# Attention rebuilt in an adaLN block: both batches' tiles by turns, scores copied to SBUF with their maximum, one exponential per tile and head, values product in fp32

**Trace summary.** How to read it: one execution, slowest core, us unless ns; L and a number is a source line. 1 busy time by engine, 2 the same in 40 slices (tenths; PEclk the granted TensorE clock), 3 DMA queues, 4 the chain that set the end, 5 groups by cost and what they waited for, 6 DMA issues and landing times.

```text
span 1864.0 us, 26868 instructions
## 1 busy us (share of the span) xinstructions
PE 1741.3 (93%) x8530; PEld 1457.1 (78%) x8530; DVE 1291.2 (69%) x2360; ACT 1041.9 (56%) x2056; POOL 968.8 (52%) x1615
## 2 busy tenths in 40 slices
PE   5789956899959999999999999999999999999998
PEld 4679845688848888888888888888888888888886
DVE  3778756788776666666666667876666666666676
ACT  2567634677555555555555555655555555555553
POOL 4332115322462554848375485936566484846653
PEclk7999978999979999999999999999999999999999
DMA  4000000000030211112121211122221111211101
GB/s 117 24 18 24 16 14 12 24 18 13 9 63 19 50 35 35 46 30 58 22 52 34 35 46 28 41 57 79 87 72 34 35 46 34 57 23 46 35 12 57
DMA packets 92013, 72.57 MB, mean 39 GB/s; under 512 B 10976, under 2 KB 90080, under 8 KB 91872
## 3 DMA queue, kind: packets, MB, share of 16 engines
q1 hardware_dynamic: 91872, 70.85, 15.1%
HBM read 62.32 MB, written 8.52 MB: 38 GB/s over the span
## 4 chain that ended last, share of the span: by engine, by line
PE 69%; DVE 1%; issue 1%; ACT 0%; DVEq 0%; ACTq 0%
PE score_ps L1122 11%; PE score_ps L1124 11%; PE score_ps L1123 11%; PE tr_ps L1159 6%; PE tr_ps L1157 6%; PE tr_ps L1158 6%; PE o_ps L1157 3%; PE o_ps L1159 3%; PE m_ps L1157 3%; PE o_ps L1158 3%; PE m_ps L1158 3%; PE m_ps L1159 3%; PE score_ps L1169 0%; DVE h_lo L1333 0%; DVE y_sb L1356 0%
## 5 line engine op out<-in xcount | busy, mean ns | idle before, releaser
L1264 ACT ACTIVATE g_sb<-c_sb,b_cols 128x512 f32<-128x512 f32 x384 | 276.2, 719 | 401.7 <-DVE c_sb L1434 296.4
L1333 DVE TENSOR_TENSOR h_lo<-g_sb,h_hi 128x512 fp32r<-128x512 f32 x512 | 390.3, 783 | 101.3 <-ACT h_hi L1268 101.3
L1122 PE MATMUL score_ps<-t_hi,w_hi 128*128 128x512 f32 x896 | 352.5, 393 | 9.7 <-DVE t_lo L1322 3.1
L1124 PE MATMUL score_ps<-t_hi,w_lo 128*128 128x512 f32 x896 | 349.8, 390 | 0.0
L1123 PE MATMUL score_ps<-t_lo,w_hi 128*128 128x512 f32 x896 | 349.8, 390 | 0.0
L1509 POOL TENSOR_TENSOR h2f<-h2f,y_sb 128x256 f32<-128x256 f32 x216 | 201.6, 968 | 284.8 <-DVE y_sb L1356 284.8
L1268 ACT ACTIVATE h_hi<-c_sb,b_cols 128x512 fp32r<-128x512 f32 x384 | 272.1, 709 | 0.0
L1122 PEld LDWEIGHTS score_ps<-t_hi,w_hi 128*128 128x128 f32 x896 | 168.8, 188 | 49.4 <-ACT p_u L1294 5.0
L1159 PE MATMUL tr_ps<-h_lo,w_both 128*128 128x512 f32 x512 | 199.3, 389 | 0.0
L1157 PE MATMUL tr_ps<-h_hi,w_both 128*128 128x512 f32 x512 | 199.2, 389 | 0.0
L1158 PE MATMUL tr_ps<-h_hi,w_both 128*128 128x512 f32 x512 | 199.2, 389 | 0.0
(11 more groups left out here) (194 smaller groups left out, 4043.6 us busy)
## 6 DMA issues: line engine op xcount, KB each, us to landing
w_raw<-w_dram SPq DMA_DIRECT2D x128, 256.0 KB, 3.0
g_rows<-gates_scratch SPq DMA_DIRECT2D x32, 512.0 KB, 8.7
x_sb<-x_dram SPq DMA_DIRECT2D x32, 128.0 KB, 2.2
x_scratch<-x_sb SPq DMA_DIRECT2D x32, 128.0 KB, 1.7
t_sums<-x_scratch SPq DMA_DIRECT2D x4, 512.0 KB, 3.5
out_dram<-t_sums SPq DMA_DIRECT2D x4, 512.0 KB, 3.3
h2f<-x_scratch SPq DMA_DIRECT2D x4, 512.0 KB, 3.7
probs_even<-wmod_dram SPq DMA_DIRECT2D x4, 256.0 KB, 4.1
```

The lines of the kernel that those rows point to most:

```text
L1122: nc.tensor.matmul(bank, hi, t_hi[p][:, b_, :], start=start, stop=False, skip_group_check=True)
L1124: nc.tensor.matmul(bank, lo, t_hi[p][:, b_, :], start=False, stop=stop, skip_group_check=True).then_inc(pe_prod, 1)
L1264: nc.scalar.activation(g_sb[:, m % 2, :], source, ACT.Gelu_apprx_tanh, bias=bias).then_inc(act_g, 1)
L1333: nc.vector.tensor_tensor(h_lo[:, m % RING, :], g_sb[:, m % 2, :], h_hi[:, m % RING, :].bitcast(F32), ALU.subtract).then_inc(dve_lo, 1)
```

**Timings so far.**

| what | value |
|---|---|
| time, median of 3 | 1868.62 us |
| profiled execution: own time, span | 1865.78 us, 1864.0 us |
| busy over the span | PE 93%, DVE 69%, ACT 56%, POOL 52% |
| attention, batch 0 and batch 1 | about 0 to 260 us and 260 to 515 us |
| blocks of the values product (first product, L561) in 60:120, 120:180, 180:240, 240:300 us | 25, 38, 51, 19 |
| the same in 300:360, 360:420, 420:480, 480:510 us | 21, 34, 48, 33 |
| PE busy in 500:510, 510:520, 520:530, 530:540 us | 8.72, 2.46, 3.27, 6.14 us |
| expert stage | about 530 us to the end, PE busy at nearly every moment |

**Reference program.**

```python
x = L0_attn_x                                        # (2, 2048, 256)
mod = (_silu(L0_c) @ L0_wmod).reshape(B, 6, 1, -1)
sa, ca, ga, sb, cb, gb = (mod[:, i] for i in range(6))
ga = sign(ga) * jnp.maximum(jnp.abs(ga), 0.25)       # gb the same
h = _layernorm(x, axis=-1) * (1 + ca) + sa
k = apply_rope(h @ Wk.T); v = h @ Wv.T
q = apply_rope(jnp.einsum('btd,hkd->bhtk', h, Wq))   # 2 heads
scores = jnp.where(causal, jnp.einsum('bhtk,bsk->bhts', q, k) * scale, -jnp.inf)
out = jnp.einsum('bhts,bsk->bhtk', softmax(scores), v)
x = x + ga * (out.transpose(0, 2, 1, 3).reshape(B, T, 256) @ Wo.T)
h = _layernorm(x, axis=-1) * (1 + cb) + sb
# gates: softmax over 8 experts, less a threshold, renormalised
g = jax.nn.gelu(jnp.einsum('td,edf->etf', h, W1) + b1[:, None, :])
x = x + gb * einsum('te,etd->td', w, einsum('etf,efd->etd', g, W2) + b2[:, None, :])
```

**Patch.** The two batches' tiles form one sequence of 32: batch 0's tiles 0 to 7, then batch 1's tile t and batch 0's tile 8 + t by turns, then batch 1's tiles 8 to 15; one static order covers it, with no wait between batches, and each batch has its own keys and values. The scores use two PSUM banks instead of four: VectorE copies each chunk, negated, to SBUF and reduces it to its extreme in the same instruction, and this frees the bank. One exponential per tile and head then runs in place over all keys; the scale is folded into the query weights. The values product and the output projection are plain fp32 products (one where there were three), so VectorE's subtractions for the low parts of the probabilities and of the attention output go. The transposes have three banks, the projections two. The normalised tiles are made by GpSimd, with the first norm's modulation as rows; the low parts of the projection's input move to VectorE, and the gate logits are made for eight tiles at once. Shown below are the sequence, the buffers and the new form of the main stages, with some of the lines they replace.

```diff
-XS = 6
-PT_SLOTS = 3
...
+HALVES = TILES // GT
...
+LEAD = 8
+AHEAD, BEHIND = 4, 2
+XS, QS, PBUF, PT_SLOTS, SUM_SLOTS = 8, 4, 2, 4, 4
+S_BANKS, T_BANKS, M_BANKS = 2, 3, 2
+G1_STEPS, G2_STEPS, WO_STEPS = 2, 12, 5
+def tile_order():
+    order = [(0, t) for t in range(LEAD)]
+    for t in range(NT - LEAD):
+        order += [(1, t), (0, LEAD + t)]
+    return order + [(1, t) for t in range(NT - LEAD, NT)]
+SEQ = tile_order()
+POS = {bt: i for i, bt in enumerate(SEQ)}
+BATCH = [b for b, _ in SEQ]
+TIME = [t for _, t in SEQ]
+HALF_ENDS = [POS[u // 2, u % 2 * GT + GT - 1] for u in range(HALVES)]
...
+def blocks_of(i, g):
+    return range(2 * g, min(2 * g + 2, TIME[i] + 1))
+def chunks_of(i):
+    return TIME[i] // 4 + 1
+def width_of(i, chunk):
+    return min(512, (TIME[i] + 1) * P - chunk * 512)
...
-        score_ps = psum("score_ps", [P, 4, 512])
-        tr_ps = psum("tr_ps", [P, 2, 512])
-        o_ps = psum("o_ps", [P, 512])
-        m_ps = psum("m_ps", [P, 512])
+        banks = [outer.enter_context(nc.psum_tensor(f"bank{i}", [P, 512], F32)) for i in range(8)]
...
+        first_keys = ExitStack()
+        with first_keys:
+            k0_hi = first_keys.enter_context(nc.sbuf_tensor("k0_hi", [P, T], F32R))
+            k0_lo = first_keys.enter_context(nc.sbuf_tensor("k0_lo", [P, T], F32R))
+            v0 = first_keys.enter_context(nc.sbuf_tensor("v0", [P, NT, HS], F32))
...
-            k_hi, k_lo = sb("k_hi", [P, T], F32R), sb("k_lo", [P, T], F32R)
-            v_hi, v_lo = sb("v_hi", [P, NT, HS], F32R), sb("v_lo", [P, NT, HS], F32R)
-            probs = [sb("probs_even", [P, NH, T]), sb("probs_odd", [P, NH, T])]
+            k1_hi, k1_lo, v1 = sb("k1_hi", [P, T], F32R), sb("k1_lo", [P, T], F32R), sb("v1", [P, NT, HS])
+            k_hi, k_lo, v_sb = (k0_hi, k1_hi), (k0_lo, k1_lo), (v0, v1)
+            probs = [sb(f"probs{i}", [P, NH, T]) for i in range(PBUF)]
...
-            pT_hi, pT_lo = sb("pT_hi", [P, PT_SLOTS, 512], F32R), sb("pT_lo", [P, PT_SLOTS, 512], F32R)
+            pT = sb("pT", [P, PT_SLOTS, 512])
...
+            q_hi, q_lo = sb("q_hi", [P, QS, NH * P], F32R), sb("q_lo", [P, QS, NH * P], F32R)
...
+            score = banks[0:S_BANKS]
+            tr_ps = banks[S_BANKS:S_BANKS + T_BANKS]
+            m_banks = banks[S_BANKS + T_BANKS:S_BANKS + T_BANKS + M_BANKS]
+            o_ps = banks[7]
...
+                    elif kind == "S":
+                        h, chunk = g // 4, g % 4
+                        if g == 0:
+                            pe.wait_ge(*done(act_rot, "rotT", i, 0, 2))
+                            pe.wait_ge(*done(dve_rot, "rotT", i))
+                            if i == 0:
+                                pe.wait_ge(s_pre_d, 7)
+                        n = AT[stage] - 1
+                        if n >= S_BANKS:
+                            pe.wait_ge(dve_M, n + 1 - S_BANKS)
+                        w, b = width_of(i, chunk), BATCH[i]
+                        keys = slice(chunk * 512, chunk * 512 + w)
+                        diag = chunk == chunks_of(i) - 1
+                        q1, q2 = (q[:, i % QS, h * P:(h + 1) * P] for q in (q_hi, q_lo))
+                        o = score_bank(stage)
+                        nc.tensor.matmul(o[:, 0:w], q1, k_hi[b][:, keys], start=True, stop=False)
+                        nc.tensor.matmul(o[:, 0:w], q1, k_lo[b][:, keys], start=False, stop=False)
+                        last = nc.tensor.matmul(o[:, 0:w], q2, k_hi[b][:, keys], start=False, stop=not diag)
+                        if diag:
+                            last = nc.tensor.matmul(o[:, w - P:w], ident_r[:], mask_r[:], start=False, stop=True)
+                        last.then_inc(pe_S, 1)
+                    elif kind == "T":
+                        pe.wait_ge(*done(act_E, "E", i, NH - 1))
+                        t_bank_free(stage)
+                        for j in blocks_of(i, g):
+                            for h in range(NH):
+                                c0 = ((j % 2) * NH + h) * P
+                                last = nc.tensor.transpose(tr_ps[T_BANK[stage]][:, c0:c0 + P],
+                                                           probs[i % PBUF][:, h, j * P:(j + 1) * P], ident_sb[:])
+                        last.then_inc(pe_T, 1)
+                    elif kind == "PV":
+                        slot = AT["T", i, g] % PT_SLOTS
+                        pe.wait_ge(*done(act_T, "T", i, g))
+                        if g == 0:
+                            if i > 0:
+                                pe.wait_ge(*done(act_O, "O", i - 1))
+                            pe.wait_ge(*done(act_V, "qkv", i))
+                        for j in blocks_of(i, g):
+                            r = slice((j % 2) * NH * P, (j % 2 + 1) * NH * P)
+                            last = nc.tensor.matmul(o_ps[:, 0:NH * P], v_sb[BATCH[i]][:, j, :], pT[:, slot, r],
+                                                    start=(j == 0), stop=(j == TIME[i]))
+                        last.then_inc(pe_PV, 1)
...
+                    elif kind == "Y":
+                        pe.wait_ge(*done(act_O, "O", i))
+                        pe.wait_ge(*done(dve_wo, "wo", BATCH[i], 0, WO_STEPS))
+                        m_bank_free(stage)
+                        for h in range(NH):
+                            last = nc.tensor.matmul(m_banks[M_BANK[stage]][:, h * D:(h + 1) * D],
+                                                    o_sb[:, h * P:(h + 1) * P], wo_ga[:, BATCH[i], h, :],
+                                                    start=True, stop=True)
+                        last.then_inc(pe_Y, 1)
...
-                                nc.tensor.matmul(o, v_hi[:, j, :], pT_hi[:, slot, r], start=(j == 0), stop=False)
-                                nc.tensor.matmul(o, v_hi[:, j, :], pT_lo[:, slot, r], start=False, stop=False)
-                                last = nc.tensor.matmul(o, v_lo[:, j, :], pT_hi[:, slot, r], start=False,
-                                                        stop=(j == t))
...
+                    elif kind == "E":
+                        n = chunks_of(i)
+                        if n > 1:
+                            act.wait_ge(*done(dve_N, "N", i, g))
+                            bias = neg[:, i % 2, g:g + 1]
+                        else:
+                            act.wait_ge(*done(dve_M, "M", i, 4 * g))
+                            bias = top[:, i % 2, g, 0:1]
+                        if i >= SUM_SLOTS:
+                            act.wait_ge(*done(dve_x1, "Y", i - SUM_SLOTS))
+                        p = probs[i % PBUF][:, g, 0:(TIME[i] + 1) * P]
+                        nc.scalar.activation(p, p, ACT.Exp, bias=bias, scale=-1.0,
+                                             accum_out=sums[:, i % SUM_SLOTS, g:g + 1]).then_inc(act_E, 1)
+                    elif kind == "T":
+                        n = len(blocks_of(i, g)) * NH * P
+                        act.wait_ge(*done(pe_T, "T", i, g))
+                        if AT[stage] > PT_SLOTS:
+                            act.wait_ge(pe_PV, AT[stage] - PT_SLOTS)
+                        nc.scalar.activation(pT[:, AT[stage] % PT_SLOTS, 0:n], tr_ps[T_BANK[stage]][:, 0:n],
+                                             ACT.Copy).then_inc(act_T, 1)
+                    elif kind == "O":
+                        act.wait_ge(*done(pe_PV, "PV", i, groups_of(i) - 1))
+                        if i > 0:
+                            act.wait_ge(*done(pe_Y, "Y", i - 1))
+                        nc.scalar.activation(o_sb[:], o_ps[:, 0:NH * P], ACT.Copy).then_inc(act_O, 1)
...
-                            nc.scalar.activation(probs[t % 2][:, h, chunk * 512:chunk * 512 + w],
-                                                 score_ps[:, chunk, 0:w], ACT.Exp,
-                                                 bias=neg[:, h:h + 1], scale=SCALE,
-                                                 accum_out=sums[:, t % 4, h, chunk:chunk + 1]).then_inc(act_E, 1)
...
+                    elif kind == "M":
+                        h, chunk = g // 4, g % 4
+                        dve.wait_ge(*done(pe_S, "S", i, g))
+                        if i >= PBUF:
+                            dve.wait_ge(*done(pe_T, "T", i - PBUF, groups_of(i - PBUF) - 1))
+                        elif g == 0:
+                            dve.wait_ge(pe_pre, len(PRE))
+                        w = width_of(i, chunk)
+                        nc.vector.tensor_scalar(probs[i % PBUF][:, h, chunk * 512:chunk * 512 + w],
+                                                score_bank(stage)[:, 0:w], -1.0, HUGE, ALU.mult, ALU.min,
+                                                accum_out=top[:, i % 2, h, chunk:chunk + 1]).then_inc(dve_M, 1)
+                    elif kind == "N":
+                        n = chunks_of(i)
+                        dve.wait_ge(*done(dve_M, "M", i, g * 4 + n - 1))
+                        nc.vector.tensor_reduce(neg[:, i % 2, g:g + 1], top[:, i % 2, g, 0:n], AX_X,
```

(67 more changed lines are left out.)

1073 lines of the change are left out of this document (513 added, 560 removed).

**Predicted.** Only the attention, about 520 us, changes; the seam's idle time and VectorE cost time there. The sum 35 + 5 (clock) + 30 - 27, and some 12 us more, gives 55 us less: 1814 us, range 1786 to 1848 us.

**Outcome.** The kernel now needs 3.7% less time.

The changed kernel takes 1799.68 us (median of 4 runs, 1798.36 to 1800.27) where the kernel before takes 1868.44: a ratio of 0.9631, with a 95% interval from 0.9615 to 0.9648. It is 68.8 us faster, inside the forecast range. Several of the forecast's terms had other sizes than it gave them, and two were missing.

What follows compares the result with a forecast made beforehand.

Steps and rivals of the forecast that it cites:

- The seam, the full wait between the batches: Attention, 240 to 320 us: one sequence without the wait removes about 35 us of idle time and 5 us of slow clock.
- Small tiles beside large ones: Attention: small tiles that overlap with large ones save some 12 us more.
- VectorE's relief: Attention, both batches: without the low-part subtractions on VectorE, TensorE's hidden short waits shrink, saving 20 to 40 us.
- Dearer products on TensorE: Values product and output projection: fp32 at 0.40 to 0.45 us a block against 0.34 us adds 20 to 35 us.
- The way to the other side: Attention: score banks and in-place exponential stall TensorE 2.5 us on 32 tiles; with dearer products, near 1885 us; slower: 0.05.

**Why the range held, and which of its terms did not.**

The main cause of the 68.8 us is that TensorE no longer stands idle in the attention. In the 520 us of before it was busy 418.1 us and idle 101.9 us; in the same part after, 453.5 us long, it is busy 424.5 us and idle 29.0 us. That is 72.9 us less idle time and 6.4 us more busy time, 66.5 us between the two profiled executions. The largest piece lies around the change of batch, 240 to 320 us, where idle time falls from 35.5 to 0.3 us. 14 us lie in the first 120 us and 22 us behind 320 us. Which of the edits removed how much of it stays open in the main, as the steps show.

- **The seam, the full wait between the batches: 35 us of idle time and 5 us for the slow clock.** The place and the size were right: 35.2 us of idle time went there. TensorE's work from 240 to 320 us also lost 8.5 us to the slower clock in before (an estimate from windows of 2 us) and nothing after. The reason given, the wait for all stages of batch 0, fits the full wait: from 262 to 284 us TensorE was idle 16.4 us at a granted clock of 0.57, waiting in turn 6.7 us for batch 0's last norm and 7.7 and 2.9 us for batch 1's first ones. A wait in the changed kernel that lets the norms of two tiles pass ahead of it cost only 9.5 us (1812.7 against 1803.2 us), most of it slower clock. This fits a seam that costs by starting again from nothing, and less by the wait as such, but the full wait was not tried in the changed kernel.
- **Small tiles beside large ones: 12 us.** Not borne out. With the batches one behind the other and no wait between, the kernel took 1803.2 us, 3.5 us more. Small tiles alone keep TensorE busy 57 of 60 us there.
- **VectorE's relief: 20 to 40 us.** In the kernel before the direction was right, and the size possible: with the fp32 values product alone it fell by 25 us to 1844.5 us. Adding back the dearer product gives 37 to 44 us for the relief (an estimate: 11.5 or all of 19 us). In the changed kernel the same part is worth little: with the split product put back it took 1808.4 us, 8.7 us more. The forecast took this as one term, but it depends on what else limits the kernel. Its reading was also wrong: fewer blocks from 120 to 180 us than in the next 60 us do not show waits for VectorE. With the fp32 product alone the kernel makes 184 transposes of probabilities from 120 to 240 us, as before, and gains among the small tiles instead.
- **Dearer products on TensorE: 20 to 35 us, taken as 27.** Nearly right in TensorE's own time. By the starts of the products it is 0.43 against 0.36 us a block, 19 us, and about 5 us for the output projection (an estimate from the same two prices). The 0.40 us that it rested on was misread, and met the truth by luck: the 16 records of 6.4 us in all were 8 products, 0.80 us each. Of the 19 us only 11.5 reach the end: with three fp32r products and nothing else changed, low parts left out, the kernel took 1788.2 us. TensorE's busy time rose by 6.4 and not by 24 us. The slower clock around the seam explains some 8 us of that; the rest is not resolved, as recorded busy time also holds short waits.
- **The way to the other side: two score banks and a whole tile's exponential stall TensorE.** It did not happen. The score products of full width had 0.0 us of recorded idle time ahead of them, and waits hidden in their records can be 10 us at most (112 groups, 91 ns each, an estimate). VectorE's copy that frees a bank takes 0.69 us a chunk. Its price was also added up wrong: 2.5 us on 32 tiles on top of 1814 us is 1894 us and not 1885.
- **What was left out: the single projection bank.** The projection, the rotated tile's transposes and the output projection shared one PSUM bank in before, and each tile passes it three times. 12.5 us of TensorE's idle time in before ended when this bank was emptied. In the changed kernel with batches in sequence, a weak wait between them and the split product put back, taking the second bank away cost 31.3 us (1823.2 to 1854.5 us), and 50 transposes of probabilities passed from 60 to 120 us, as before, against 72. With the old split of all banks, which also has one projection bank, it cost 14.8 us and 62 passed. So the second bank helps, but how much is open between these.
- **What was left out: where the norm is made, and the end of the attention.** 32.9 us of TensorE's idle time in before ended with a normalised tile from VectorE, a good half of it at the seam. GpSimd makes these tiles in the changed kernel, and 16 us of TensorE's idle time end with them; no run moved the norm alone. In the other direction, the stretch from the last values product to the first expert product grew from 19.5 to 27.6 us. The gate logits of the last eight tiles stand in it, in one row of 7.0 us where the last tile's took 1.0 us.

So the forecast came 14 us too high, and that its range held is in part luck. The turns were put too high, and a second projection bank, a norm on GpSimd and a longer end were not in the sum.

What stays open is how the 69 us divide. Nearly every kernel here has its own static order, and the order alone may make 20 us. The changed kernel with batches in sequence, weak wait and split product took 1823.2 us, and the same with fewer buffers and another order took 1801.0 us. Shares under 20 us from kernels with a new order are therefore bounds, not prices. Firm are the total and the place of the idle time. Firm is also that turns, fp32 values product and the absence of a weak wait are together not needed to reach about 1801 us, the low part of v not counted. The parts that every such kernel kept, the score copy with one exponential per tile and head and the norm on GpSimd, were not taken away singly.

**What to carry to other kernels.**

Sum TensorE's busy and idle time by stretch before pricing single operations: here 102 us of idle time stood against 6 us of change in its busy time. Where a repeated block ends and starts from nothing, look at the start of the next one: here TensorE stood idle 16.4 of 22 us at it, and a wait that let two tiles' norms run ahead left 5.9 us idle in 60. Look for a PSUM bank that every tile passes several times: here taking the second one away cost 31 us, and 15 us where the other banks were split differently too. When work is put together into larger groups, look at the last group: it may stand alone at the end. Where the order is static, a difference of a per cent between two variants may be the order's and not the variant's.

**What the runs showed of the hardware.**

An fp32 product of 256 columns is recorded as two matmuls and takes 0.43 us of TensorE, against 0.12 us for one in fp32r, so three fp32r products (0.36 us) are only 0.07 us cheaper. In these kernels it then depends on VectorE, which makes the low parts, whether they pay. Copying a PSUM chunk of 128x512 to SBUF with its extreme takes VectorE 690 ns and 83 ns for the accumulator, where reducing it to the maximum alone took 687 ns. The granted clock can be at its lower level while TensorE is recorded as busy: from 440 to 450 us of the kernel after it was 0.50 beside 9.01 of 10 us, with gate products of nine columns in a row. A matmul's recorded length overlaps the next one's, so the busy share hides short waits. In this stretch of before the product of line 563 starts at 222.38 us and the next could follow 0.12 us behind it. It follows 0.48 us behind, and only 0.20 us of that is shown as idle:

```profile
222.38 0.28 PE L563 MATMUL o_ps<-pT_hi,v_lo 128*128 128x256 f32 x1
222.86 0.44 PE L619 MATMUL tr_ps<-ident_sb,xn 128*128 128x128 f32 x2 [0.20 <-DVE xn L908]
```
